# Pre-norm attention and ternary FFN on 8 cores: proj of the last four blocks one block behind, in seven products from block 4's on

### What does this kernel compute?

```python
x = x + attn(_layernorm(x), w_qkv, w_o)      # one head: softmax over that axis of size 1 is 1
x = x + ffn(_layernorm(x), W_fc, ln_w, ln_b, W_proj)

def absmean(W):                              # ternary weights
    Ws = W / (mean(abs(W)) + 1e-6)
    return sign(Ws) * minimum(round(abs(Ws)), 1.0)

def ffn(x, W_fc, ln_w, ln_b, W_proj):        # W_fc [4096,1024], W_proj [1024,4096]
    h = einsum('btd,hd->bth', x, absmean(W_fc))
    h = layernorm(gelu(h), ln_w, ln_b)       # over the 4096 hidden
    return einsum('bth,dh->btd', h, absmean(W_proj))
```

### Which lines change?

In blocks 3 to 7 proj runs one block behind: TensorE interleaves the fc of block b with "slots" of block b-1's proj, eight matmuls each, one entry of factors to two slots. Block 3's fc is thus alone on TensorE. Block 3's proj is in eight products (`PLAIN`, 64 slots), the proj of blocks 4 to 7 in seven (`SEVEN`, 56 slots). Block 7's proj stands alone at the end. ScalarE scales gelu's result and makes the high terms (`scaled`, `hi`), VectorE sums of quarters and the low terms (`second_half`). The factors `EF` are stored to memory through GpSimd's queue and loaded back by SyncE into a ring of four (`RG`), beside the matching factor of W_proj (`RQ`), which is written to memory once, in blocks 0 to 3. In blocks 4 to 7 the rows for the next block's fc are moved out and in through ScalarE's queue. The scale of ln_w is 4 instead of 16.

```diff
+    dgf = nc.dram_tensor("gfac", [2, 7, 4, 128, 2, 1024], F16, kind="Internal").ap()
+    dqf = nc.dram_tensor("qfac", [8, 4, 128, 2048], F8, kind="Internal").ap()
...
+        PLAIN = [(0, 0, 0, True, None), (1, 1, 0, False, (0, 0)), (0, 3, 1, True, None), (1, 2, 1, False, (0, 1)),
+                 (3, 0, 0, True, None), (2, 1, 0, False, (1, 0)), (3, 3, 1, True, None), (2, 2, 1, False, (1, 1))]
+        SEVEN = [(0, 0, 0, True, (0, 0)), (1, 1, 1, True, (0, 0)), (6, 6, 0, False, (0, 1)), (4, 5, 1, True, (1, 1)),
+                 (3, 4, 0, False, (1, 1)), (5, 2, 1, False, (0, 1)), (2, 7, 0, False, (1, 0))]
+        products = lambda p: PLAIN if p == NF else SEVEN
...
+        def slots_behind(b, c):
+            if b <= NF:
+                return 0
+            if b == NF + 1:
+                return 6 + 50 * max(c - 6, 0) // 49
+            start = 2 * entries_before(b - 1)
+            inner = 2 * entries_before(b) - 8 - start
+            return start + inner * (c + 1) // 56
...
+            def load_entry(p, e):
+                k, q = (e - entries_before(p)) // 4, (e - entries_before(p)) % 4
+                f, w = products(p)[k][0:2]
+                if e == 0:
+                    sync.wait_ge(p_proj, 4 * NF)
+                    sync.wait_ge(*sums_stored(8))
+                    sync.wait_ge(*sums_stored(9))
+                    sync.wait_ge(d_qf, 256)
+                if e >= 4:
+                    sync.wait_ge(p_rr, e - 3)
+                pair = {0: 0, 1: 1, 2: 1, 3: 2, 4: 2, 5: 3, 6: 3}[f]
+                if p == NF and f in (0, 3):
+                    pair = 2
+                sync.wait_ge(d_ef[pair], 16 * (made_before(8 * (p - NF) + 2 * q + 1, pair) + 1))
+                sync.dma_start(out=RG[e % 4][:].rearrange("p c s i t -> p (c s i t)"),
+                               in_=dgf[p % 2, f, q].rearrange("p c e -> p (c e)")).then_inc(d_rr[e % 4], 16)
+                sync.dma_start(out=RQ[e % 4][:].rearrange("p i d -> p (i d)"), in_=dqf[w, q]).then_inc(d_rr[e % 4], 16)
...
+            def scaled(n, half):
+                C, s = (C1, C2)[half][n % 2], n % 8
+                scalar.wait_ge(v_sx, 2 * n + half + 1)
+                scalar.wait_ge(a_q, 2 * n + half + 1)
+                for i in range(2):
+                    j = 16 * half + 2 * s + i
+                    scalar.activation(out=C[:, i, :], in_=C[:, i, :], func=AF.Copy,
+                                      scale=lnw[:, j:j + 1]).then_inc(a_w, 1)
+            def hi(n, k):
+                if k == 0:
+                    scalar.wait_ge(a_w, 4 * (n - 8) + 2)
+                elif k == 1:
+                    scalar.wait_ge(a_w, 4 * (n - 8) + 4)
+                elif k == 2:
+                    scalar.wait_ge(v_m1, n - 7)
+                else:
+                    scalar.wait_ge(v_m2, n - 7)
+                if made_before(n, k):
+                    scalar.wait_ge(d_ef[k], 16 * made_before(n, k))
+                C = (C1 if k in (0, 2) else C2)[n % 2]
+                if k == 0:
+                    scalar.activation(out=EF[0][:, 0, 0, :, :], in_=C[:, :, 0:256], func=AF.Copy).then_inc(a_h, 1)
+                else:
+                    scalar.activation(out=EF[k][:, :, 0, :, :], in_=quarters(C[:]), func=AF.Copy).then_inc(a_h, 1)
...
+            def proj_slot():
+                e = slot[0] // 2
+                p = next(p for p in range(NF, NB) if e < entries_before(p + 1))
+                k, q, g = (e - entries_before(p)) // 4, (e - entries_before(p)) % 4, slot[0] % 2
+                opens = products(p)[k][3]
+                if g == 0:
+                    tensor.wait_ge(d_rr[e % 4], 32 * (e // 4 + 1))
+                if q == 0:
+                    bank_is_free(p, k, g)
+                last = None
+                for c in range(2):
+                    for i in range(2):
+                        for t in range(2):
+                            last = tensor.matmul(out=bank_of(p, k, g), lhsT=RG[e % 4][:, c, t, i, 128 * g:128 * g + 128],
+                                                 rhs=RQ[e % 4][:, 2 * c + i, :],
+                                                 start=(opens and q == 0 and c == 0 and i == 0 and t == 0),
+                                                 stop=(q == 3 and c == 1 and i == 1 and t == 1),
+                                                 skip_group_check=True)
+                if g == 1:
+                    last.then_inc(p_rr, 1)
+                elif q == 3:
+                    last.then_inc(p_pr, 1)
+                slot[0] += 1
+            def proj_until(slots):
+                while slot[0] < slots:
+                    proj_slot()
...
+                proj_until(slots_behind(b, -1))
                 for s in range(8):
-                    n = 8 * (b - NF - 1) + s
-                    a_bank = fcb(b)[:, 1024 + 512 * (n % 2):1536 + 512 * (n % 2)]
+                    n = 8 * (b - NF) + s
+                    m = n - 8
+                    f = 7 * (b - NF - 1)
                     if s == 0:
-                        tensor.wait_ge(v_lo, 4 * b + 4)
-                        tensor.wait_ge(v_pf, 4 * b - 2)
-                        if b == NF + 1:
-                            tensor.wait_ge(v_cmb, 1)
-                    if n >= 2:
+                        tensor.wait_ge(v_f, f + 1)
+                        tensor.wait_ge(a_g1, 8)
+                        tensor.wait_ge(a_g21, 8)
+                    if m >= 2:
                         tensor.wait_ge(a_g21, n - 1)
-                    product(1, s, a_bank, True).then_inc(p_p1, 1)
-                    if n >= 1:
-                        tensor.wait_ge(v_c12, n)
+                    product(1, s, a_of(m), True).then_inc(p_p1, 1)
+                    proj_until(slots_behind(b, 7 * s))
+                    if s >= 1:
+                        tensor.wait_ge(v_c22, m)
+                        product(4, s - 1, a_of(m - 1), False).then_inc(p_p4, 1)
+                    proj_until(slots_behind(b, 7 * s + 1))
+                    if s == 0:
+                        tensor.wait_ge(v_f, f + 4)
+                    if b == NF + 1:
+                        tensor.wait_ge(v_qs, max(s + 1, len(QS_AT)))
+                    if m >= 1:
+                        tensor.wait_ge(v_c12, m)
                     product(5, s, c_bank, True).then_inc(p_p5, 1)
-                    if s >= 1:
-                        tensor.wait_ge(v_g1, n)
-                        if s == 1:
-                            tensor.wait_ge(v_pf, 4 * b)
-                        proj_a(b, tile_of(4 * s - 4), 4 * s - 4)
-                        proj_a(b, tile_of(4 * s - 3), 4 * s - 3)
-                    if n >= 1:
-                        tensor.wait_ge(v_c11, n)
+                    proj_until(slots_behind(b, 7 * s + 2))
+                    if m >= 1:
+                        tensor.wait_ge(v_c11, m)
                     product(2, s, d_bank, True).then_inc(p_p2, 1)
-                    tensor.wait_ge(a_c1, n + 1)
-                    product(6, s, a_bank, False).then_inc(p_p6, 1)
-                    if s >= 1:
-                        tensor.wait_ge(v_g2, n)
-                        proj_a(b, tile_of(4 * s - 2), 4 * s - 2)
-                    tensor.wait_ge(a_c6, n + 1)
-                    product(7, s, a_bank, False).then_inc(p_p7, 1)
-                    if s >= 1:
-                        proj_a(b, tile_of(4 * s - 1), 4 * s - 1)
-                    tensor.wait_ge(a_c5, n + 1)
-                    if n == 0:
-                        tensor.wait_ge(v_s4, 1)
+                    proj_until(slots_behind(b, 7 * s + 3))
+                    if s == 0:
+                        tensor.wait_ge(v_f, f + 6)
+                    tensor.wait_ge(a_c1, m + 1)
+                    product(6, s, a_of(m), False).then_inc(p_p6, 1)
+                    proj_until(slots_behind(b, 7 * s + 4))
+                    tensor.wait_ge(a_c5, m + 1)
                     product(3, s, c_bank, False).then_inc(p_p3, 1)
-                    tensor.wait_ge(v_c22, n + 1)
-                    product(4, s, a_bank, False).then_inc(p_p4, 1)
...
+                    proj_until(slots_behind(b, 7 * s + 5))
+                    tensor.wait_ge(a_c6, m + 1)
+                    product(7, s, a_of(m), False).then_inc(p_p7, 1)
+                    proj_until(slots_behind(b, 7 * s + 6))
+                    if s == 0:
+                        if b > NF + 1:
+                            tensor.wait_ge(v_r, reads_before(b - 1))
+                        else:
+                            tensor.wait_ge(v_pf, 4 * NF)
+                        sums(b - 1, free_bank(b - 1))
+                proj_until(slots_behind(b, 55) + 2)
+                tensor.wait_ge(v_c22, m + 1)
+                product(4, 7, a_of(m), False).then_inc(p_p4, 1)
+            proj_until(2 * entries_before(NB - 1))
+            proj_until(2 * entries_before(NB - 1) + 6)
+            tensor.wait_ge(v_r, reads_before(NB - 1))
+            sums(NB - 1, free_bank(NB - 1))
```

(262 more changed lines are left out.)

823 lines of the change are left out of this document (433 added, 390 removed).

### What did one profiled run look like?

One profiled execution on the slowest core, in us unless ns is written; L12 is line 12 of the kernel. 1 busy time (PEld: TensorE's weight loads), 2 busy tenths in 40 slices (PEclk: granted clock), 3 DMA queues, 4 the chain that ended last, 5 costly groups with the idle time before them and its releaser, 6 DMA issues.

```text
span 1873.8 us, 27345 instructions; the slowest of 8 cores (1869.5 to 1873.8 us)
## 1 busy us (share of the span) xinstructions
PE 1801.6 (96%) x10138; PEld 993.3 (53%) x10138; DVE 1263.9 (67%) x1925; ACT 567.8 (30%) x738; POOL 34.0 (2%) x67
## 2 busy tenths in 40 slices
PE   7199999999999998999999999999999999999999
PEld 3144444444444444444445677467764777467764
DVE  5888846677678786368774777657774777645653
ACT  0379761133034321022230233313331233313320
POOL 0000000000000000000000000000000000000000
PEclk9589999999999999999999999999999999999999
DMA  9956695300542008400203001210113001110002
GB/s 295 338 176 180 184 292 154 113 1 1 155 160 91 1 8 234 141 12 23 68 1 113 24 23 57 79 68 1 46 46 112 24 24 57 34 68 1 1 1 79
DMA packets 54867, 163.35 MB, mean 87 GB/s; under 512 B 6224, under 2 KB 20688, under 8 KB 52816
## 3 DMA queue, kind: packets, MB, share of 16 engines
q1 hardware_dynamic: 45664, 128.57, 22.0%
q0 software_dynamic: 9072, 33.03, 5.0%
HBM read 130.12 MB, written 31.46 MB: 86 GB/s over the span
## 4 chain that ended last, share of the span: by engine, by line
PE 84%; DVE 5%; DMA 5%; DVEq 2%; issue 2%; ACT 2%; SPq 1%; ACTq 0%; POOLq 0%
PE FB L720 21%; PE FB L868 10%; PE PB L868 10%; PE PB L825 9%; PE PB L671 9%; PE FB L686 6%; PE PB L686 6%; PE FB L671 6%; PE PB L741 3%; PE FB L615 2%; DMA WF<-wf 2%; PE FB L741 1%; DMA XE<-x 1%; DMA XR<-wv 1%; DMA out<-XE 1%
## 5 line engine op out<-in xcount | busy, mean ns | idle before, releaser
L720 PE MATMUL FB<-LT,QF 128*128 128x512 f16 x2048 | 447.6, 379 | 0.4 <-DVE XE L1052 0.3
L720 PEld LDWEIGHTS FB<-LT,QF 128*128 128x128 fp8e4 x2048 | 200.2, 98 | 242.3 <-issue 1.3
L825 PE MATMUL PB<-QP,G 128*128 128x512 fp8e4 x1024 | 223.8, 381 | 1.4 <-DVE XE L1076 1.4
L479 ACT ACTIVATE GTQ<-FB 128x512 f32<-128x512 f32 x128 | 76.0, 594 | 356.6 <-PE FB L720 239.8
L671 PE MATMUL PB<-QP,GG 128*128 128x512 fp8e4 x768 | 178.0, 379 | 0.0
L686 PE MATMUL FB<-QP,GG 128*128 128x512 fp8e4 x768 | 166.8, 379 | 0.0
L825 PEld LDWEIGHTS PB<-QP,G 128*128 128x128 f16 x1024 | 100.5, 98 | 123.6 <-issue 4.7
L686 PEld LDWEIGHTS FB<-QP,GG 128*128 128x128 f16 x768 | 74.9, 98 | 89.5
L868 PE MATMUL PB<-LTW,QF 128*128 128x256 f16 x1024 | 117.5, 273 | 2.2 <-DVE C L1494 1.3
L671 PEld LDWEIGHTS PB<-QP,GG 128*128 128x128 f16 x768 | 75.1, 98 | 81.6
L671 PE MATMUL FB<-QP,GG 128*128 128x512 fp8e4 x512 | 117.7, 379 | 0.0
(11 more groups left out here) (228 smaller groups left out, 2137.2 us busy)
## 6 DMA issues: line engine op xcount, KB each, us to landing
XR<-wp SPq DMA_DIRECT2D x64, 512.0 KB, 5.7
XR<-x SPq DMA_DIRECT2D x48, 512.0 KB, 5.6
XE<-x POOLq DMA_DIRECT2D x32, 512.0 KB, 3.6
out<-XE POOLq DMA_DIRECT2D x31, 512.0 KB, 2.9
WF<-wf SPq DMA_DIRECT2D x15, 1024.0 KB, 32.0
blocks<-TR SPq DMA_DIRECT2D x28, 512.0 KB, 2.8
XR<-blocks SPq DMA_DIRECT2D x112, 128.0 KB, 3.0
XS<-x SPq DMA_DIRECT2D x12, 512.0 KB, 11.9
```

What stands on the lines that cost most here:

```text
L479: scalar.activation(out=GT(c), in_=F[j % 4], func=AF.Gelu, scale=1.0 / LS(b)).then_inc(a_gelu, 1)
L720: last = tensor.matmul(out=F[j % 4], lhsT=QF[:, j, 128 * d:128 * d + 128], rhs=LT[:, s, d, :], start=(d == 0 and s == 0), stop=(d == 7 and ...
L825: last = tensor.matmul(out=P[tg % 2][:, 512 * hh:512 * hh + 512], lhsT=G[:, j, s, 128 * tg:128 * tg + 128], rhs=QP[:, j, 512 * hh:512 * hh ...
```

### How long did it take before?

| | before |
|---|---|
| time, median of 3 | 1879.43 us |
| span of the profiled execution, slowest core (this execution has no separate timing; the runs were 1878.64 to 1880.75 us) | 1873.8 us |
| TensorE busy | 1801.6 us, 96% |
| VectorE busy | 1263.9 us, 67% |
| ScalarE busy | 567.8 us, 30% |
| granted TensorE clock, mean of the slowest core | 0.985 |
| hardware DMA queue q1 | 128.57 MB, 22.0% of 16 engines' span |
| GpSimd's DMA queue q0 | 33.03 MB, 5.0% of 16 engines' span |

### What did the forecast say?

TensorE was taken to bound the kernel, so the matmuls left and VectorE keeping ahead would count. 1879 - 55 saved + 22 of losses = 1846 us; 1843 us was predicted, 1824 to 1868 in 8 of 10 cases.

### Did it help?

Run time went up by 3.1%.

The changed kernel takes 1935.04 us, the median of 4 runs (1931.58 to 1946.38), against 1879.19 us for the kernel before (the median of 4): a ratio of 1.0309, 95% interval 1.0279 to 1.0339. It is 56 us slower; 1843 us was forecast, with 1868 us as the upper bound.

A forecast was written before the change was run, and what follows sets the result against it.

The forecast's parts named there:

- The saving of 55 us: Proj of the four seven-product blocks: 448 instead of 512 matmuls each, 256 x 0.216 us saved, all on the path.
- little cost for switching: TensorE between fc products and proj: switching costs next to nothing, eight proj matmuls take 1.72 us between two products.
- The forecast's own sum: Whole kernel: 1879 - 55 + 22 = 1846 us, with the likeliest time put at 1843 us.
- VectorE as the risk: Seven-product blocks and block 3's fc: VectorE's in-order queue could become the bound, about 1900 us; slower had chance 0.09.
- 175 us of VectorE work in 200 us a block: Seven-product blocks: sums of factors, rows, reads and next block's factors fill some 175 of about 200 us; before: 68%.
- 7 us of stalls to block 3's fc: Block 3's fc, alone for about 111 us beside about 106 us of VectorE work, loses 7 us.
- the strongest way to end slower: VectorE's queue, ScalarE waiting, bounds seven-product blocks at about 220 us, block 3's fc at 130: about 1900 us; slower 0.09.
- That should hold: Last proj: factor loads need about 219 GB/s, the hardware queue gives 312 at full use; about 2 us for late entries.
- The start of block 4: Start of block 4: a loss of 6 us.

The follow-up runs named there:

- light loads: Changed kernel, but from the fifth entry on only 16 of 128 partitions of each factor are loaded: 1869.20 us, ratio 0.9961 to the kernel before.
- light stores: Changed kernel, but from block 4's factors on only 16 of 128 partitions stored, loads taking block 3's factors: 1876.29 us, ratio 1.0001 to the kernel before.

### Why was the prediction wrong?

**Main cause.** The change carries factors through memory, and with them the queues moved 350 MB a core (229 on SyncE's, 109 on GpSimd's, 13 on ScalarE's) instead of 162 (129 and 33). The DMA engines' share in blocks 4 to 7 rose from 0.12 to 0.77. The rows of the next block, which go through memory before its fc can start, then landed in 9.0 us instead of 2.6 us, up to 18.7 us, and ScalarE and VectorE stood still for them in their in-order programs: TensorE idled at each later block's start. With nobody waiting for these moves but as many bytes moved the kernel took 1889.15 us instead of 1935.04; with the factor traffic of blocks 4 to 7 cut to an eighth and every wait kept, 1852.43 us, and the moves landed in 2.7 us. Those two runs show the cause from both ends: the waits for the moves alone are worth 46 us, and the load as a whole 83 us, with the waits for late factors in it.

**The saving of 55 us: held.** The forecast took 256 matmuls of 0.216 us off the path, and little cost for switching. TensorE ran 256 matmuls fewer. Eight proj matmuls between two fc products still take 1.73 us from start to start (1102.55 to 1104.28 us). With light traffic and no waits for the moves the time was 1842.89 us, so the arithmetic of the change is worth having when nothing stalls it. That this is the forecast's 1843 us is luck: this kernel lacks the traffic and the waits, and its losses do not stand where the forecast had them. The forecast's own sum was 1846 us; for the 3 us less it gave no reason.

**VectorE as the risk: the wrong engine to fear.** The forecast counted 175 us of VectorE work in 200 us a block, gave 7 us of stalls to block 3's fc, and made VectorE's in-order queue the strongest way to end slower. Inside block 5 VectorE was busy 121.4 of 150 us, 81%, and TensorE 147.9. Block 3's fc ran its 512 matmuls in 110.8 us with no gap, so that term was 0 instead of 7 us:

```profile
L1130 PE MATMUL FB<-LT,QF 128*128 128x512 f16 x512 | 110.8, 379 | 0.0
```

VectorE does stand ahead of TensorE in the waits (30.6 us for the fc factors of blocks 5 to 7), but it was itself waiting for a transfer. With the same VectorE work and no wait for the moves those 30.6 us vanished.

**The step that failed: "That should hold".** The forecast said this of one flow: it compared the loads of factors in the last proj, at 219 GB/s (768 KB in 3.45 us are 228), with 312 GB/s at full use, and allowed 2 us. It left out that inside the blocks the loads share the engines with stores, rows in and results out: at 0.216 us a matmul a block lasts some 200 us, 28 entries of 768 KB are about 110 GB/s, the stores of factors (1.75 MB in each of eight steps) about 73 GB/s, and the trace has 212 GB/s altogether. And it asked only whether the bytes fit, not what a transfer that others wait for takes when the engines are three quarters busy. Behind the start of block 4 late factors cost 17.6 us of TensorE's idle time instead of 2 (7.9 of them in the last proj), and the row moves, which the sum did not have at all, more still: the waits that lead back to them are 30.6 us at the starts of blocks 5 to 7 and 14.3 us for ScalarE's copies at the ends of the blocks before, of which 1.0 us was left in the run where nobody waited for the moves.

**The start of block 4: right place, mis-sized.** 6 us were given; it cost 18.1 us of idle time between 916 and 966 us:

```profile
920.39 5.30 PE L1194 MATMUL PB<-RQ,RG 128*128 128x512 fp8e4 x16 [3.54 <-DMA RQ<-qfac]
...
939.67 3.57 PE L1155 MATMUL FB<-LTW,QF 128*128 128x256 f16 x16 [5.41 <-DVE LTW L1799]
...
963.56 3.57 PE L1194 MATMUL PB<-RQ,RG 128*128 128x512 fp8e4 x8 [4.67 <-DMA RQ<-qfac]
```

Three whole entries (2.3 MB) were issued at 913.9 to 916.4 us, just ahead of the last row move at 918.87, which took 11.1 us to land; TensorE waited 9.7 us for entries and 7.6 us for the fc factors. In the run with light traffic the first four entries were left whole, and this loss stayed: 20.1 us (4.87, 0.68, 4.15, 2.90 and 7.49). What it would be with other places for these loads was not tried.

**A term that was missing: the clock.** The forecast's sum had no term for it. Behind the six gaps of 4.67 to 11.69 us TensorE's granted clock was down at its lower level, 1.2 GHz, for the first matmuls: 16 fc matmuls that take 1.91 us took 3.43 to 3.57 us, and 8 proj matmuls 3.57 instead of 1.89. The clock's mean over the core fell from 0.985 to 0.965.

**The books.** Before, TensorE was busy 1801.6 us; 256 matmuls fewer at 0.217 us leave 1746 us; it was busy 1772.4, 26 more, which are put down to the lower clock (the rest of this sum, not measured by itself). Idle time from 900 us on rose from 6 to 93 us (18.1 at block 4's start, 74.7 behind 966 us), 87 more. -55 + 26 + 87 = 58 us, and the span grew by 57.5 us.

**Three queues, one set of engines.** The Trainium skill, "DMA: Bandwidth & Descriptors", section "Issuing engines are not separate DMA queues", says that transfers started by the scalar, sync or GpSimd engine run on the same 16 DMA engines and interleave. The runs agree: light loads on SyncE's queue and light stores on GpSimd's each brought the moves on ScalarE's queue from 9.0 to about 4 us (4.4 and 3.8). The Trainium skill's same page, section "Queues, rings and completion order", has each DMA engine go round between the queues it has work for, packet by packet. That says that a move on a queue of its own is served along with the others and not ahead of them; in the stretch from 1105 to 1130 us the three queues' shares were

```profile
q1 hardware_dynamic: 1078, 3.03, 42.0%
q0 software_dynamic: 640, 2.29, 41.0%
q10 hardware_dynamic: 720, 1.05, 15.6%
```

so the two busy queues had equal shares of the engines, and the moves' queue 16%; whether that is the order stated or only who had work at the time, no run here separates.

**Open.** 10 us lie between light traffic with and without the waits for the moves (1852.43 and 1842.89 us); that is what the waits cost even when moves land in 3 us, and it was not split further. Every run changed the traffic of all eight cores at once, so the load on a core's own DMA engines is not separated from that on the memory behind them. Putting the moves elsewhere in the programs, or a second `TR` buffer, was not tried.

### What carries over to other kernels?

When a change sends operands through memory, add up every flow of the stage on the DMA engines, and then ask which transfers some in-order engine waits for: at a share of 0.77 a 512 KB transfer took 9.0 us where it took 2.6 at 0.12, and 3.8 to 4.4 at about 0.5. Under such load no compute engine should wait for its landing in the middle of its program: taking these waits out gave 46 us here. To issue the transfer earlier, or away from a burst, is the next thing to try; no run here shows what it gives. A wait that the trace puts down to a compute engine is followed one step further before that engine is blamed.

### What did the runs show of the hardware?

Latency under load is steep. A 512 KB store from SBUF to memory landed in 2.6 us (median) at a DMA share of 0.12, 2.7 us at 0.26, 3.8 to 4.4 us at 0.54 and 0.49, 9.0 us at 0.77, with 18.7 us in the worst case, when four factor stores and two result stores had been issued within the 12 us before it. The shares are means over some 700 us; in the 25 us around that worst case the three queues kept the engines 99% busy. The gain of removing loads (66 us) and of removing stores (59 us) adds up to far more than that of removing both (83 us).

Idle time of TensorE costs more than itself: by the sums above, 87 us of added gaps brought 26 us of slower matmuls with them, and the mean granted clock fell from 0.985 to 0.965.
